# The delta stage's solve on one triangle: VectorE operations on half the square, and their order between features

**Profile.** One profiled execution on the slowest core, in us unless ns is written; L12 is line 12 of the kernel. 1 busy time (PEld: TensorE's weight loads), 2 busy tenths in 40 slices (PEclk: granted clock), 3 DMA queues, 4 the chain that ended last, 5 costly groups with the idle time before them and its releaser, 6 DMA issues. The chain is left out here.

```text
span 4218.5 us, 156547 instructions
## 1 busy us (share of the span) xinstructions
PE 3621.9 (86%) x55223; PEld 2598.4 (62%) x55223; DVE 3108.4 (74%) x11539; ACT 2354.8 (56%) x6928; POOL 1715.1 (41%) x2544
## 2 busy tenths in 40 slices
PE   5879999999999977898899889888898885677776
PEld 5646666666666655666666666666666664445454
DVE  5745555555555576999999999999999995555556
ACT  3546666666666555666666666666666652233332
POOL 3436666666666640222222222222222223333334
PEclk9979999999999999999999999999999997899889
DMA  3000000000000013222222221222212222000001
GB/s 106 0 0 1 1 0 0 0 0 0 0 0 0 1 38 61 46 43 43 43 38 46 43 45 35 46 43 43 44 37 47 43 44 54 1 0 0 0 0 41
DMA packets 354300, 108.90 MB, mean 26 GB/s; under 512 B 291640, under 2 KB 344400, under 8 KB 353744
## 3 DMA queue, kind: packets, MB, share of 16 engines
q1 hardware_dynamic: 351456, 100.17, 11.3%
q10 hardware_dynamic: 2288, 1.18, 0.1%
HBM read 54.09 MB, written 47.19 MB: 24 GB/s over the span
## 5 line engine op out<-in xcount | busy, mean ns | idle before, releaser
L720 POOL TENSOR_SCALAR soft_probs<-soft_probs,soft_inv 128x128 f32<-128x128 f32 (+1 forms) x1024 | 765.7, 765 | 381.8 <-DVE soft_inv L762 381.8
L1382 ACT COPY delta_featT<-delta_ps_f 128x512 f32<-128x512 f32 x1024 | 580.9, 618 | 404.9 <-PE delta_ps_f L1497 404.6
L818 ACT ACTIVATE soft_probs<-soft_probs,soft_neg_max 128x128 f32<-128x128 f32 (+1 forms) x1024 | 452.4, 444 | 341.4 <-DVE soft_neg_max L778 341.3
L756 DVE COPY soft_probsT<-soft_ps_t 128x768 f32<-128x768 f32 x256 | 245.1, 958 | 477.5 <-PE soft_ps_t L896 477.5
L1497 PE MATMUL delta_ps_f<-const_ident,delta_feat_k 128*128 128x128 f32 x2048 | 424.7, 289 | 129.3 <-DVE delta_feat_q L1221 64.2
L1221 DVE SCALAR_TENSOR_TENSOR delta_feat_q<-delta_y_q 128x256 f32<-128x256 f32 x1024 | 497.0, 485 | 24.7 <-ACT delta_y_k L1408 22.6
L1228 DVE TENSOR_TENSOR delta_feat_k<-delta_y_k 128x256 f32<-128x256 f32 x1024 | 429.2, 419 | 0.0
L1497 PE MATMUL delta_ps_f<-const_ident,delta_feat_q 128*128 128x128 f32 x2048 | 394.6, 275 | 0.2 <-issue 0.2
L1482 PE MATMUL delta_ps_j<-w_delta_qkvb,delta_hT 128*128 128x512 f32 x768 | 387.1, 612 | 0.5 <-ACT delta_hT L1399 0.5
L1320 DVE TENSOR_TENSOR delta_products<-delta_solved,delta_coeff 128x31 f32<-128x31 f32 (+15 forms) x992 | 374.4, 377 | 5.9
L1318 DVE TENSOR_TENSOR delta_solved<-delta_solved,delta_products 128x31 f32<-128x31 f32 (+15 forms) x992 | 355.0, 358 | 22.9 <-issue 14.4
(11 more groups left out here) (283 smaller groups left out, 8120.0 us busy)
## 6 DMA issues: line engine op xcount, KB each, us to landing
delta_lanes<-scratch_gram SPq DMA_DIRECT2D x64, 272.0 KB, 3.8
scratch_solved<-delta_solved SPq DMA_DIRECT2D x64, 256.0 KB, 3.3
delta_inverse<-scratch_solved SPq DMA_DIRECT2D x256, 64.0 KB, 2.3
scratch_gram<-delta_gram SPq DMA_DIRECT2D x128, 68.0 KB
scratch_gram<-delta_gram SPq DMA_DIRECT2D x256, 34.0 KB, 2.2
scratch_before<-residual SPq DMA_DIRECT2D x32, 128.0 KB, 1.8
scratch_after<-residual SPq DMA_DIRECT2D x256, 16.0 KB, 1.5
residual<-scratch_after SPq DMA_DIRECT2D x32, 128.0 KB, 2.1
```

Of the source, the lines that this page charges most:

```text
L720: pool.tensor_scalar(probs[w][:, i, cols], probs[w][:, i, cols], inv[w][:, i, j:j + 1], None, ALU.mult).then_inc(probs_ready, 1)
L818: mm = act.activation(probs[w][:, i, cols], probs[w][:, i, cols], ACT.Exp, scale=-1.0, bias=neg_max[w][:, i, j:j + 1], accum_out=sums[w][: ...
L1382: act.copy(featT[i][:, :, :].rearrange("p n (c s) -> p c n s", c=2)[:, :, :, 0:L], ps_f[i][:, :].rearrange("p (c n s) -> p c n s", c=2, s= ...
```

**Old kernel.**

| what | value |
|---|---|
| median of three runs | 4221.97 us |
| the profiled execution's own time | 4220.35 us |
| its span | 4218.5 us |
| busy over the span: PE, DVE, ACT, POOL | 3621.9, 3108.4, 2354.8, 1715.1 us |
| busy in 2800 to 3000 us (inside the delta stage): PE, DVE, ACT, POOL | 179.63, 189.37, 130.21, 51.17 us |
| granted TensorE clock there, share of full speed | 0.99 |

**Task.**

```python
hk = relu parts of hk and -hk, 128 wide;  hk = concat([hk * roll(hk, 1), hk * roll(hk, 2)])   # 256 wide; hq likewise
hk = hk / hk.sum(-1, keepdims=True)
denom_acc = jnp.cumsum(hk, axis=2)
key_denom = einsum('bhsd,bhsd->bhs', denom_acc of the row before, hk)      # 1 in the first row
hb = hb * key_denom;  hk = hk / (key_denom + EPS)
def step(W, inp):
    q_t, k_t, v_t, b_t = inp
    v_old = jnp.einsum('bhd,bhdv->bhv', k_t, W)
    W = W + jnp.einsum('bhd,bhv->bhdv', k_t, b_t * (v_t - v_old))
    return W, jnp.einsum('bhd,bhdv->bhv', q_t, W)
```

**Patch.** The operations of the preparation on the whole square are replaced by operations on its lower triangle (`scaled_g`, the reduction) or upper triangle (`coeff`), in two pieces: 16x16 for one half of the rows and 16x32 for the other (or 16x32 and 16x16). The mask is applied to the two 16x16 blocks on the diagonal alone. The small operations on 32 elements are rewritten, eight in place of nine, and the preparation has 16 operations in place of 14. In the loop over slots, the operations of slot 6 come behind its features; in all other slots they are divided over the four places ahead of the features.

```diff
@@ -962,11 +962,11 @@
     LATE = ["Q12", "Q13", "Ta0", "Tb0", "O0", "Ta1", "Tb1", "O1"]
 
     COLUMNS = L - 1
-    PREPARE = 14
+    PREPARE = 16
     LANE_OPS = PREPARE + 2 * COLUMNS
 
-    OPS_TO = {6: 2, 7: 4, 8: 13, 9: 18, 10: 26, 11: 31, 12: 36, 13: 41, 14: 46, 15: 51}
-    OPS_NEXT = {0: 56, 1: 62, 2: 68, 3: 76}
+    OPS_TO = {6: 3, 7: 6, 8: 14, 9: 20, 10: 28, 11: 33, 12: 38, 13: 43, 14: 48, 15: 53}
+    OPS_NEXT = {0: 58, 1: 64, 2: 70, 3: 78}
     DEN_SLOT, O_SLOT, STATS_SLOT, APPLY_SLOT, AGAIN_SLOT = {13: 0, 2: 1}, {4: 0, 7: 1}, 2, 11, 14
     w_qkvb = weight["delta_qkvb"][:, :].rearrange("p (h c) -> p h c", c=QKVB)
     with ExitStack() as ctx:
@@ -1272,7 +1272,14 @@
 
             def solve_op(item, n, w):
 
-                across = lambda t: t.unsqueeze(1).broadcast_to([P, L, L])
+                HALF = L // 2
+                low_rows = ((slice(0, HALF), slice(0, HALF)), (slice(HALF, L), slice(0, L)))
+
+                def on_diagonal(t):
+
+                    a = t[:, 0:1]
+                    return bass.AP(a.tensor, a.offset, [a.ap[0], [HALF * (L + 1), 2], [L, HALF], [1, HALF]])
+
                 square = lambda t: t[:, :].rearrange("p (t s) -> p t s", t=L)
                 scaled_g = square(products)
                 out = solved[w]
@@ -1284,32 +1291,35 @@
                     dve.reciprocal(isk, lanes[:, :, L]).then_inc(lane_done, 1)
                     return
                 dve.wait_ge(lane_done, count(item, LANE_OPS, n))
-                if n == 1:
-                    dve.tensor_tensor(scaled_g, G, across(isk), ALU.mult).then_inc(lane_done, 1)
-                elif n == 2:
-                    dve.tensor_tensor(scaled_g, scaled_g, square(const["strict32"]), ALU.mult).then_inc(lane_done, 1)
+                if n in (1, 2):
+                    rows_of, cols_of = low_rows[n - 1]
+                    dve.tensor_tensor(scaled_g[:, rows_of, cols_of], G[:, rows_of, cols_of],
+                                      isk[:, cols_of].unsqueeze(1).broadcast_to([P, HALF, cols_of.stop]), ALU.mult).then_inc(lane_done, 1)
                 elif n == 3:
-                    dve.tensor_reduce(kd, scaled_g, AX, ALU.add).then_inc(lane_done, 1)
-                elif n == 4:
+                    dve.tensor_tensor(on_diagonal(products), on_diagonal(products), on_diagonal(const["strict32"]), ALU.mult).then_inc(lane_done, 1)
+                elif n in (4, 5):
+                    rows_of, cols_of = low_rows[n - 4]
+                    dve.tensor_reduce(kd[:, rows_of], scaled_g[:, rows_of, cols_of], AX, ALU.add).then_inc(lane_done, 1)
+                elif n == 6:
                     dve.tensor_tensor(kd, kd, isk, ALU.mult).then_inc(lane_done, 1)
-                elif n == 5:
-                    dve.tensor_tensor(kd, kd, const["first32"][:, :], ALU.add).then_inc(lane_done, 1)
-                elif n == 6:
-                    dve.tensor_scalar(e, kd, EPS, None, ALU.add).then_inc(lane_done, 1)
                 elif n == 7:
-                    dve.reciprocal(e, e).then_inc(lane_done, 1)
+                    dve.scalar_tensor_tensor(out=e, in0=kd, scalar=EPS, in1=const["first32"][:, :], op0=ALU.add, op1=ALU.add).then_inc(lane_done, 1)
                 elif n == 8:
-                    dve.tensor_tensor(kd, kd, e, ALU.mult).then_inc(lane_done, 1)
+                    dve.reciprocal(m, e).then_inc(lane_done, 1)
                 elif n == 9:
+                    dve.scalar_tensor_tensor(out=kd, in0=e, scalar=-EPS, in1=m, op0=ALU.add, op1=ALU.mult).then_inc(lane_done, 1)
+                elif n == 10:
                     dve.tensor_tensor(kd, kd, lanes[:, :, L + 1], ALU.mult).then_inc(lane_done, 1)
-                elif n == 10:
+                elif n == 11:
                     dve.tensor_tensor(c, kd, isk, ALU.mult).then_inc(lane_done, 1)
-                elif n == 11:
-                    dve.tensor_tensor(m, c, e, ALU.mult).then_inc(lane_done, 1)
                 elif n == 12:
-                    dve.scalar_tensor_tensor(out=m, in0=m, scalar=-1.0, in1=isk, op0=ALU.mult, op1=ALU.mult).then_inc(lane_done, 1)
+                    dve.scalar_tensor_tensor(out=m, in0=c, scalar=-1.0, in1=m, op0=ALU.mult, op1=ALU.mult).then_inc(lane_done, 1)
                 elif n == 13:
-                    dve.tensor_tensor(coeff[:, :, :], G, across(m), ALU.mult).then_inc(lane_done, 1)
+                    dve.tensor_tensor(m, m, isk, ALU.mult).then_inc(lane_done, 1)
+                elif n in (14, 15):
+                    rows_of, cols_of = (slice(0, HALF), slice(0, L)) if n == 14 else (slice(HALF, L), slice(HALF, L))
+                    dve.tensor_tensor(coeff[:, rows_of, cols_of], G[:, rows_of, cols_of],
+                                      m[:, cols_of].unsqueeze(1).broadcast_to([P, HALF, cols_of.stop - cols_of.start]), ALU.mult).then_inc(lane_done, 1)
                 else:
                     j, add = divmod(n - PREPARE, 2)
                     r, later = j + 1, L - 1 - j
@@ -1333,22 +1343,18 @@
                     if not live(2 if late else 1):
                         n = last
                     solving, of = (s - 2, u) if late else (s - 1, 1 - u)
-                    for i in range(2):
-                        if n < last:
+                    for part in range(5):
+                        share = 0 if slot == min(OPS_TO) and part < 4 else -(-(last - n) // max(1, 4 - part))
+                        for _ in range(share):
                             solve_op(solving, n, of)
                             n += 1
-                        if live(phase):
-                            if i == 0:
+                        if part < 4 and live(phase):
+                            if part == 0:
                                 wait_for_features(item, V)
-                            q_features(item, V, i, w)
-                        if n < last:
-                            solve_op(solving, n, of)
-                            n += 1
-                        if live(phase):
-                            k_features(item, V, i)
-                    while n < last:
-                        solve_op(solving, n, of)
-                        n += 1
+                            if part % 2 == 0:
+                                q_features(item, V, part // 2, w)
+                            else:
+                                k_features(item, V, part // 2)
                     if slot in DEN_SLOT:
                         g2 = DEN_SLOT[slot]
                         if live(2 + g2):
```

**Outcome.** Run time went down by 1.0%.

The changed kernel takes 4177.93 us (median of 4 runs, 4173.72 to 4184.41) against 4221.80 us of the kernel before (median of four runs): ratio 0.9898, 95% interval 0.9881 to 0.9916, or 43.9 us less. The profiled execution took 4173.72 us with a span of 4171.8 us; VectorE is busy 194.81 of 200 us from 2800 to 3000 us (189.37 before), TensorE 184.02 (179.63 before).

What follows compares the result with a forecast made beforehand. VectorE's time per item, about 59 us, was taken to bound the delta stage. Savings of 1.1, 0.2 and 0.9 us made 2.2 us per item, 70 us over 32, taken as about 60: 4162 us, range 4138 to 4195.

Steps and rivals of the forecast that it cites:

- a sum of 70: Delta stage: 2.2 us saved per item, 70 us over 32 items, from shorter preparation and less waiting for the lanes' transfer.
- 10 us taken off for TensorE: Delta stage: TensorE, near its own limit, has a few microseconds per item to follow, so about 60 us is taken.
- VectorE sets the pace: Middle of delta stage: VectorE busy 189 of 200 us, about 59 us per item; TensorE waits for its features.
- half-size operations: Preparation: seven half-size operations sum to 3.95 us against 4.85; with overlap of records, about 1.1 us less per item.
- one operation fewer: Preparation: one small operation disappears, 0.2 us saved per item.
- the wait for the lanes: Solve's first operation waits 1.5 us per item for a transfer; behind four features (1.4 us), 0.9 us is saved.
- neighbouring records overlap by 0.08 us: VectorE's preparation: neighbouring records overlap by about 0.08 us, so three more operations cost nothing like their full length.
- The strongest way to end slower: Last features reach TensorE 1.2 us late in two slots per item, delaying lanes and VectorE: +35 us, 4257 us; slower: 0.04.

**Why the prediction was nearly right in the time and wrong in two terms of its sum.**

The kernel went from 4221.8 to 4177.9 us, ratio 0.9898 (0.9881 to 0.9916). The main cause is that VectorE, which sets the pace of the delta stage, lost about 2.3 us of work and waiting per item (72.6 us over 32 items, measured without the new spreading of the solve operations over their slots) and got back 0.9 us (30 us, measured as that spreading's price) through operations that stand right behind the one they depend on. The time lies in the range of 4138 to 4195 us, above the 4162 us forecast; 43.9 us were saved where 60 were forecast from a sum of 70. That it lies so near is in part luck: 10 us taken off for TensorE, which no run bears out, and a wait counted some 0.3 us per item too small made up for part of a cost of 30 us that had been left out.

- VectorE sets the pace, and what it saves comes through: right. With the triangle alone the kernel took 4179.4 us (37.5 us less than the 4216.9 us before in that comparison), with slot 6's operations behind its features alone 4178.5 us (38.3 less), and with both, the other slots in the old order, 4144.2 us (72.6 less). The parts add.
- The preparation saves 1.1 us per item by half-size operations and 0.2 us by one operation fewer: nearly right. The mask and the reduction on 512 elements took 0.68 us as reckoned, and the triangle alone was worth 37.5 / 32 = 1.17 us.
- Of the wait for the lanes 0.9 us per item are saved and an uneven part stays: too little. The wait fell from 54.0 us in 32 items to 5.2 us in two, and moving the operations alone was worth 38.3 / 32 = 1.20 us. Four features gave the transfer enough time almost everywhere.
- About 10 us are taken off the sum because TensorE is near its own limit: wrong. The kernel with the triangle and slot 6's operations behind its features, but no even division, ran at 4144.2 us, 72.6 us below before, which is the whole sum of 70 us. TensorE followed.
- The step that failed is the sum itself, which had no term for the even division: in all slots but slot 6 the solve operations are spread over the four places ahead of the features. It cost 0.0071 x 4217 = 30 us: 4144.2 us without it, ratio 0.9827 (0.9810 to 0.9843), against 0.9898 with it; on the square preparation it cost 27.5 us (4206.0 against 4178.5). In the old order most solve operations stood alone between operations that did not need them; the even division raises the pairs, in which an operation stands right behind the one it depends on, from 17 to 26 per item. The first of a pair takes 0.117 us longer from its start to the next one's, so nine pairs are 1.05 us per item against 0.94 measured. The prediction reckoned that neighbouring records overlap by 0.08 us; that held for neighbours that do not need each other, while the second of a pair starts some 0.03 us behind the first one's record. With all operations behind their slot's features, 64 pairs, the kernel took 4315.9 us, slower than before by 97.5 us, though VectorE's idle stretches of more than 0.05 us hardly grew (1.0 us per item against 0.9 us without the even division).
- The strongest way to end slower, late features that delay the lanes and make VectorE wait: it did not happen. TensorE's weight loads waited longer for q features (58.9 us in 1,100 us before, 74.8 after), but the lanes' wait vanished. With every slot's features ahead of all its solve operations TensorE's wait was 23.9 us and the kernel the slowest.

The price of a pair stood in the trace of before. There a product of 247 elements is followed by a feature in one place of the item and by the addition that needs it in another:

```profile
2550.60 0.40 DVE L1320 TENSOR_TENSOR delta_products<-delta_solved,delta_coeff 128x247 f32<-128x247 f32 x1
2550.93 0.41 DVE L1221 SCALAR_TENSOR_TENSOR delta_feat_q<-delta_y_q 128x256 f32<-128x256 f32 x1
```

```profile
2500.64 0.40 DVE L1320 TENSOR_TENSOR delta_products<-delta_solved,delta_coeff 128x247 f32<-128x247 f32 x1
2501.08 0.42 DVE L1318 TENSOR_TENSOR delta_solved<-delta_solved,delta_products 128x247 f32<-128x247 f32 x1
```

The records are equally long (0.40 us), but the feature starts 0.33 us after the product's start and the addition 0.44 us. The Trainium skill, "Perfetto Trace Analysis", section "Optimizing Scalar/DVE Operations", says that the write-acknowledgement half of an operation's overhead overlaps with the next instruction; the 0.33 us agree, and the 0.44 us show that the dependent addition got no such overlap. The Trainium skill, "VectorE: DVE Perf Modes", section "The DRAIN you can't avoid", says that the next operation does not start until the pipe empties, that one that is not held starts earlier, as the feature does here, and that eight copies took as long with a semaphore after each as with one after the last. If semaphores cost as little here as in those copies, the division would have cost nothing; the measured 30 us decide against that for operations that wait for one another.

The triangle's and the division's shares are measured by runs; that the 0.117 us of a pair come from the wait for the semaphore of the operation ahead, and from its write, is argued from the records and was not measured by itself.

**What to carry to other kernels.**

When one engine sets the pace and works on two independent streams, alternate them one by one: here a dependent operation right behind its predecessor cost 0.12 us that an unrelated one in between would have hidden. An operation that waits for a transfer belongs behind work that does not need it; four features of 0.34 us each removed nearly all of a wait of 1.7 us. Count adjacent dependent pairs of each new order, as the edit's own counts of operations and elements do not show them.

**What the runs showed of the hardware that had not been expected.**

A VectorE record can grow by more than a microsecond while GpSimd works, and the excess stays with the moment when the operations on VectorE change places. GpSimd's multiplication of the outputs in the kernel before:

```profile
2552.80 1.95 POOL L1117 TENSOR_TENSOR delta_o<-delta_o,delta_den 128x1024 f32<-128x1024 f32 x1 [5.58 <-DVE delta_den L1249]
```

and VectorE's operation that began in it, in the same kernel:

```profile
2553.04 1.98 DVE L1221 SCALAR_TENSOR_TENSOR delta_feat_q<-delta_y_q 128x256 f32<-128x256 f32 x1
```

In the changed kernel, first GpSimd and then VectorE:

```profile
2532.60 1.95 POOL L1117 TENSOR_TENSOR delta_o<-delta_o,delta_den 128x1024 f32<-128x1024 f32 x1 [7.01 <-DVE delta_den L1249]
```

```profile
2532.83 2.00 DVE L1330 TENSOR_TENSOR delta_products<-delta_solved,delta_coeff 128x255 f32<-128x255 f32 x1
```

A feature of 0.42 us and a product of 0.42 us each last 2.0 us and end 0.27 to 0.28 us after GpSimd's record. This is what lifts the 255-element product's mean to 1.21 us and lowers the q feature's from 489 to 420 ns: the stall changed its bearer and hardly its size, so neither mean is a gain or a loss of the change. The coefficient's halves bear another such stall, beside GpSimd's operations of 128x256: their means sum to 1.14 + 0.83 us, against 1.49 us for the whole square before. Summed over the delta stage, with each VectorE record held against the lower quartile of its own operation and shape and excesses over 0.15 us counted, the stalls come to 155 us before and 151 us after, nearly 5 us per item.

Not every operation is stretched. In an earlier multiplication of the kernel before, GpSimd and then VectorE:

```profile
2511.41 1.91 POOL L1117 TENSOR_TENSOR delta_o<-delta_o,delta_den 128x1024 f32<-128x1024 f32 x1 [4.38 <-DVE delta_den L1249]
```

```profile
2512.44 0.26 DVE L1238 TENSOR_TENSOR delta_qk<-delta_ps_g,const_causal 128x128 f32<-128x128 f32 x1
2512.62 0.83 DVE L1320 TENSOR_TENSOR delta_products<-delta_solved,delta_coeff 128x112 f32<-128x112 f32 x1
```

The first of the two reads one input from PSUM and keeps its 0.26 us; the second reads both from SBUF and lasts 0.83 us in place of 0.27. In the delta stage of the kernel before, all 28 such products with a PSUM input that started inside a multiplication of GpSimd, and 80 batch-norm operations with one SBUF input, were within 0.02 us of their usual length, while all 62 operations with two SBUF inputs that started there were longer by 0.5 us or more. So was one scaling of 128x128 elements with a single large SBUF input, the only one that started there. The Trainium skill, "SBUF — State Buffer", section "SBUF: two separate sides", says that GpSimd and a VectorE operation with two SBUF inputs share a port pair under an exclusive lock for the whole instruction; the records agree with it. No run took GpSimd's work away, so the lock as the cause is argued and not shown.
